# Opening the gate and up products with half units, and spreading the norm and weight work over three engines

## The edit

Gate and up of units 0 to 7 are each done as two half units of 256 columns: first the eight halves of pair 0, which need only the `xn_lo` of pair 0, then (from m = -8) the eight halves of pair 1; units 8 and on are whole. Down starts at m = 0 as before. The two batches of a pair's norm statistics move from DVE to ACT for the first norm of pairs 2 to 7 and the second norm of pairs 2, 4 and 6 (two passes with `accum_out`). The shift (minus mean times inverse deviation) moves from DVE to POOL. POOL makes the low parts of weight blocks 0 to 4, 11, 12, 18 and 19, DVE the others. The steps of pair 2 are moved to other places, and the buffer of hidden units has 8 places in place of 7.

```diff
-POOL_LOW = 6
+POOL_LOWS = (0, 1, 2, 3, 4, 11, 12, 18, 19)
...
+OPEN = 8
 LEAD = 6
-HRING = 7
+HRING = 8
...
-        def pair_at(m, first, second):
+        def pair_at(m, two, even, odd):
             for p in range(PAIR, NP):
-                if base(p // 2) + (second if p % 2 else first) == m:
+                step = two if p == PAIR else odd if p % 2 else even
+                if step is not None and base(p // 2) + step == m:
                     return p
             return None
 
+
         def routed_at(m, off):
             at = m - off + LEAD
-            return at // NJ if at % NJ == 0 and 0 <= at // NJ < NG else None
+            return at // NJ if at % NJ == 0 and 0 < at // NJ < NG else None
 
         def wait_low(eng, j):
-            if j < POOL_LOW:
-                eng.wait_ge(wl_pool, j + 1)
+            pool_made = sum(i <= j for i in POOL_LOWS)
+            if j in POOL_LOWS:
+                eng.wait_ge(wl_pool, pool_made)
             else:
-                eng.wait_ge(wl_dve, j - POOL_LOW + 1)
+                eng.wait_ge(wl_dve, j + 1 - pool_made)
+
+
+
+        def projection(n, half):
+            return n if n < OPEN and half == 0 else n + OPEN
+
+        def projected_at(m):
+
+            if m < 0:
+                return m + OPEN, 1
+            return (m + LEAD, None) if OPEN <= m + LEAD < NU else None
+
+        def columns(half):
+            return slice(0, GTOK) if half is None else slice(half * PTOK, (half + 1) * PTOK)
+
+        def width(half):
+            return GTOK if half is None else PTOK
...
+        def act_stats(act, ch, src, p, tot, less, dev, ready):
+            for i in range(PAIR):
+                last = nc.scalar.activation(unread[:, i, :], src[:, i, :], ACT.Identity, accum_out=tot[:, p, i, :])
+            ch.link(last)
+            ch.link(nc.scalar.activation(less[:, p], tot[:, p], ACT.Copy, scale=-1.0 / C))
+            for i in range(PAIR):
+                last = nc.scalar.activation(unread[:, i, :], src[:, i, :], ACT.Square, bias=less[:, p, i, :],
+                                            accum_out=dev[:, p, i, :])
+            ch.link(last)
+            nc.scalar.sem_inc(ready, 1)
+
+        def act_stats1(act, ch, p):
+            act.wait_ge(x_loaded[p], 16)
+            act_stats(act, ch, x_nat[:, p % XRING], p, tot1, less1, dev1, var1_ready)
+
+        def act_stats2(act, ch, p):
+            act.wait_ge(nat_ready, p + 1)
+            act_stats(act, ch, tail_at(p).rearrange("p (s c) -> p s c", c=C), p, tot2, less2, dev2, var2_ready)
...
-        def act_silu(act, n):
-            act.wait_ge(gate_done, n + 1)
+        def act_silu(act, n, half):
+            e = projection(n, half)
+            act.wait_ge(gate_done, e + 1)
             if n >= HRING:
                 act.wait_ge(hl_ready, n - HRING + 1)
-            nc.scalar.activation(hidden[:, n % HRING, :], ps_gate[:, n % 2, :], ACT.Silu,
+            nc.scalar.activation(hidden[:, n % HRING, columns(half)], ps_gate[:, e % 2, 0:width(half)], ACT.Silu,
...
+            act_stats1(act, ch, 2)
+            act_stats1(act, ch, 3)
+            act_norm1(act, 2)
+            act_norm1(act, 3)
+            weight_high(act, 4)
             act_norm2(act, 0)
+            act_exp(act, 2)
             act_x_high(act, 0)
-            weight_high(act, 4)
+            weight_high(act, 5)
+            act_silu(act, 0, 0)
+            weight_high(act, 6)
+            act_silu(act, 1, 0)
+            weight_high(act, 7)
+            act_silu(act, 2, 0)
+            act_silu(act, 3, 0)
             act_norm2(act, 1)
-            act_norm1(act, 2)
+            act_silu(act, 4, 0)
             act_x_high(act, 1)
-            act_exp(act, 2)
-            act_norm1(act, 3)
-            weight_high(act, 5)
-            for m in range(-LEAD, NU):
+            act_silu(act, 5, 0)
+            act_silu(act, 6, 0)
+            act_silu(act, 7, 0)
+            act_route_exp(act, 0)
...
-        def pool_rsqrt(pool, ve, rs, p, ready, done):
+        def pool_rsqrt(pool, ch, p, ve, rs, less, nm, ready, done, dev=None, fold=1.0):
             pool.wait_ge(ready, p + 1)
-            nc.gpsimd.tensor_tensor(rs[:, p], ve[:, p], halfpow[:].unsqueeze(2), ALU.pow).then_inc(done, 1)
+            if dev is not None:
+                ch.link(nc.gpsimd.tensor_scalar(ve[:, p], dev[:, p], C * EPS, fold / C, ALU.add, ALU.mult))
+            ch.link(nc.gpsimd.tensor_tensor(rs[:, p], ve[:, p], halfpow[:].unsqueeze(2), ALU.pow))
+            nc.gpsimd.tensor_tensor(nm[:, p], less[:, p], rs[:, p], ALU.mult).then_inc(done, 1)
+
+        def pool_scale1(pool, ch, p):
+            pool_rsqrt(pool, ch, p, ve1, rs1, less1, nm1, var1_ready, nm1_ready, dev1 if p > 1 else None)
+
+        def pool_scale2(pool, ch, p):
+            pool_rsqrt(pool, ch, p, ve2, rs2, less2, nm2, var2_ready, nm2_ready,
+                       dev2 if p > 1 and p % 2 == 0 else None,
+                       1.0 / (XSCALE * XSCALE))
...
             pool.wait_ge(sums_ready, 1)
             pool_weight_low(pool, 0)
             pool_weight_low(pool, 1)
-            pool_rsqrt(pool, ve2, rs2, 0, var2_ready, rs2_ready)
-            pool.wait_ge(sums_ready, 2)
+            pool_scale1(pool, ch, 2)
+            pool_scale1(pool, ch, 3)
+            pool_scale2(pool, ch, 0)
+            pool.wait_ge(sums_ready, 3)
             pool_weight_low(pool, 2)
+            pool.wait_ge(sums_ready, 4)
             pool_weight_low(pool, 3)
-            pool_rsqrt(pool, ve1, rs1, 2, var1_ready, rs1_ready)
-            pool_rsqrt(pool, ve2, rs2, 1, var2_ready, rs2_ready)
-            pool_rsqrt(pool, ve1, rs1, 3, var1_ready, rs1_ready)
+            pool.wait_ge(x2_ready, 2)
             pool_weight_low(pool, 4)
-            pool_weight_low(pool, 5)
-            for m in range(-LEAD, NU):
-                if (p := pair_at(m, -3, -2)) is not None and p > 3:
-                    pool_rsqrt(pool, ve1, rs1, p, var1_ready, rs1_ready)
-                if (p := pair_at(m, 10, 19)) is not None:
-                    pool_rsqrt(pool, ve2, rs2, p, var2_ready, rs2_ready)
+            pool_scale2(pool, ch, 1)
+            for m in range(-OPEN, NU):
+                if (p := pair_at(m, None, -3, -2)) is not None and p > 3:
+                    pool_scale1(pool, ch, p)
+                if (p := pair_at(m, 8, None, 15)) is not None and p < 4:
+                    pool.wait_ge(sums_ready, KH * p + 1)
+                    pool_weight_low(pool, 11 if p == 2 else 18)
+                if (p := pair_at(m, 9, None, 16)) is not None and p < 4:
+                    pool.wait_ge(sums_ready, KH * p + 2)
+                    pool_weight_low(pool, 12 if p == 2 else 19)
+                if (p := pair_at(m, 12, 10, 19)) is not None:
+                    pool_scale2(pool, ch, p)
...
-        def dve_shift1(dve, p):
-            dve.wait_ge(rs1_ready, p + 1)
-            nc.vector.scalar_tensor_tensor(nm1[:, p], mv1[:, p, :, 0:1], -1.0, rs1[:, p], ALU.mult,
-                                           ALU.mult).then_inc(nm1_ready, 1)
-
-        def dve_shift2(dve, p):
-            dve.wait_ge(rs2_ready, p + 1)
-            nc.vector.scalar_tensor_tensor(nm2[:, p], mv2[:, p, :, 0:1], -1.0, rs2[:, p], ALU.mult,
-                                           ALU.mult).then_inc(nm2_ready, 1)
...
+            dve_values(dve, ch, 1, 0)
+            dve_scan(dve, ch, 1, 0)
             dve_stats2(dve, ch, 0)
+            dve_values(dve, ch, 1, 1)
+            dve_scan(dve, ch, 1, 1)
             dve_sums(dve, ch, 1, 0)
             dve_sums(dve, ch, 1, 1)
-            dve_shift2(dve, 0)
-            dve_inverse(dve, ch, 0, sums_ready)
+            dve_inverse(dve, ch, 0)
+            dve_x_low(dve, 0)
             dve_inverse(dve, ch, 1)
             dve_mix(dve, ch, 0)
             dve_mix(dve, ch, 1)
             dve_residual(dve, 1)
-            dve_x_low(dve, 0)
-            dve_stats1(dve, ch, 2)
+            dve_prod(dve, 0, 0)
+            dve_prod(dve, 1, 0)
             dve_stats2(dve, ch, 1)
-            dve_shift1(dve, 2)
-            dve_shift2(dve, 1)
-            dve_stats1(dve, ch, 3)
-            dve_shift1(dve, 3)
+            dve_weight_low(dve, 5)
+            dve_prod(dve, 2, 0)
+            dve_weight_low(dve, 6)
+            dve_prod(dve, 3, 0)
+            dve_prod(dve, 4, 0)
             dve_x_low(dve, 1)
-            for m in range(-LEAD, NU):
+            dve_weight_low(dve, 7)
+            dve_prod(dve, 5, 0)
+            dve_prod(dve, 6, 0)
+            dve_route_logits(dve, ch, 0)
+            dve_values(dve, ch, 2, 0)
+            dve_values(dve, ch, 2, 1)
+            dve_prod(dve, 7, 0)
+            dve_route_weights(dve, ch, 0)
...
-        def project(n, gu, acc):
+        def project(n, half, gu, acc):
             g, j = n // NJ, n % NJ
-            tok = slice(g * GTOK, (g + 1) * GTOK)
+            tok = slice(g * GTOK + columns(half).start, g * GTOK + columns(half).stop)
             for kh in range(KH):
```

(143 more changed lines are left out.)

10 lines of the change are left out of this document (5 added, 5 removed).

## What the kernel has to compute

```python
# x, ctx: 16 batches x 128 tokens x 256 channels
x = x + tanh(g_xattn) * wkv(k=layernorm(x), v=ctx)   # a decaying softmax scan over the 128 tokens
h = layernorm(x)                                      # then a mixture of 32 experts, 8 picked per token
c = top-8 softmax weights of h @ gate_weight.T, those under 0.05 dropped, scaled to sum 1
out = x + tanh(g_ffn) * sum_e c[:, e] * ((silu(h @ Wg[e].T) * (h @ Wu[e].T)) @ Wd[e].T)   # 96 hidden each
```

## Baseline

| what | value |
|---|---|
| time, median of 3 runs (range) | 436.46 us (436.12 to 436.72) |
| the profiled execution, and its span | 437.27 us, 435.5 us |
| PE busy over the span | 396.3 us (91%) |
| DVE | 323.2 us (74%) |
| ACT | 182.5 us (42%) |
| POOL | 26.8 us (6%) |
| chain that ended last | PE 73%, DVE 22%, issue 3%, DMA 1% |

### Its profile

One profiled execution on the slowest core, in us unless ns is written; L12 is line 12 of the kernel. 1 busy time (PEld: TensorE's weight loads), 2 busy tenths in 40 slices (PEclk: granted clock), 3 DMA queues, 4 the chain that ended last, 5 costly groups with the idle time before them and its releaser, 6 DMA issues.

```text
span 435.5 us, 5334 instructions
## 1 busy us (share of the span) xinstructions
PE 396.3 (91%) x1936; PEld 186.0 (43%) x1936; DVE 323.2 (74%) x613; ACT 182.5 (42%) x310; POOL 26.8 (6%) x33
## 2 busy tenths in 40 slices
PE   1115999999999999999999999999999999999997
PEld 1012444444445444444445444444444444444442
DVE  5995599999977889787767889787756664445556
ACT  5526448364448535243248436243235323332232
POOL 2244000000011000000011000000000000000000
PEclk9999999999999999999999999999999999999999
DMA  7720154332500001000000000000000010000001
GB/s 250 259 73 37 36 177 149 110 96 87 181 2 0 2 1 48 2 0 2 0 1 2 0 17 34 2 0 0 2 0 2 0 49 2 0 2 0 2 0 48
DMA packets 11449, 18.19 MB, mean 42 GB/s; under 512 B 1184, under 2 KB 7328, under 8 KB 11424
## 3 DMA queue, kind: packets, MB, share of 16 engines
q1 hardware_dynamic: 11136, 17.83, 12.5%
q10 hardware_dynamic: 288, 0.04, 0.1%
HBM read 15.77 MB, written 2.10 MB: 41 GB/s over the span
## 4 chain that ended last, share of the span: by engine, by line
PE 73%; DVE 22%; issue 3%; DMA 1%; ACT 0%; POOL 0%; DVEq 0%; ACTq 0%
PE ps_acc L709 24%; PE ps_gate L685 23%; PE ps_up L685 23%; DVE G L446 3%; DVE w_lo L498 3%; DVE hidden L505 3%; DVE G L434 2%; DVE h_lo L358 2%; DVE G L439 2%; DVE st L396 1%; DVE G L450 1%; DVE hidden L512 1%; DMA x_nat<-in_x 1%; PE ps_h L666 1%; DVE F L427 1%
## 5 line engine op out<-in xcount | busy, mean ns | idle before, releaser
L287 ACT ACTIVATE hidden<-ps_gate 128x512 f32<-128x512 f32 x96 | 57.3, 597 | 211.0 <-PE ps_gate L685 210.9
L505 DVE TENSOR_TENSOR hidden<-hidden,ps_up 128x512 f32<-128x512 f32 x96 | 65.8, 686 | 94.7 <-PE ps_up L685 83.3
L709 PE MATMUL ps_acc<-h_hi,w_hi 128*128 128x512 f16 x192 | 72.8, 379 | 2.1 <-DVE h_lo L358 1.1
L685 PE MATMUL ps_up<-xn_hi,w_hi 128*128 128x512 f16 x192 | 73.3, 382 | 0.0
L685 PE MATMUL ps_up<-xn_lo,w_hi 128*128 128x512 f16 x192 | 73.3, 382 | 0.0
L685 PE MATMUL ps_gate<-xn_hi,w_lo 128*128 128x512 f16 x192 | 73.3, 382 | 0.0
L685 PE MATMUL ps_gate<-xn_lo,w_hi 128*128 128x512 f16 x192 | 73.3, 382 | 0.0
L685 PE MATMUL ps_gate<-xn_hi,w_hi 128*128 128x512 f16 x192 | 73.2, 381 | 0.0
L685 PE MATMUL ps_up<-xn_hi,w_lo 128*128 128x512 f16 x192 | 73.1, 381 | 0.0
L709 PE MATMUL ps_acc<-h_lo,w_hi 128*128 128x512 f16 x192 | 72.8, 379 | 0.0
L709 PE MATMUL ps_acc<-h_hi,w_lo 128*128 128x512 f16 x192 | 72.8, 379 | 0.0
(11 more groups left out here) (101 smaller groups left out, 324.9 us busy)
## 6 DMA issues: line engine op xcount, KB each, us to landing
w_stage<-in_weights SPq DMA_DIRECT2D x24, 384.0 KB, 3.1
x_nat<-in_x SPq DMA_DIRECT2D x8, 256.0 KB, 4.1
ctxT<-in_ctx SPq DMA_DIRECT2D x8, 256.0 KB, 5.2
xT<-in_xt SPq DMA_DIRECT2D x8, 256.0 KB, 5.8
out_y<-xT SPq DMA_DIRECT2D x8, 256.0 KB, 2.1
gate_w<-in_gate ACTq DMA_DIRECT2D x1, 32.0 KB, 2.8
par<-in_params ACTq DMA_DIRECT2D x1, 4.0 KB, 2.4
```

The costliest lines, as they stand in the source:

```text
L287: nc.scalar.activation(hidden[:, n % HRING, :], ps_gate[:, n % 2, :], ACT.Silu, scale=GU_UNSCALE).then_inc(silu_ready, 1)
L505: nc.vector.tensor_tensor(h, h, ps_up[:, n % 3, :], ALU.mult).then_inc(prod_ready, 1)
L685: last = nc.tensor.matmul(acc, w[:, j, col], xx[:, kh, tok], start=(kh == 0 and i == 0), stop=(kh == KH - 1 and i == 2))
L709: last = nc.tensor.matmul(ps_acc[:, m, :], w[:, j, col], h[:, n % SRING, :], start=(j == 0 and i == 0), stop=(j == NJ - 1 and i == 2), ski ...
```

## Measured

Change in run time: +0.28%.

The changed kernel takes 437.8 us (median of 13 runs, 437.19 to 438.48) where the kernel before, timed beside it, takes 436.62 us: a ratio of 1.0028, with a 95% interval of 1.0019 to 1.0036. It is slower by about a quarter of a per cent, against a forecast of 428.5 us. The profiled execution has a span of 436.2 us.

What follows compares the result with a forecast made beforehand. The prediction took PE's column work as the bound: a ceiling near 12 us from filling the opening, less 3 to 4 us given back, leaves a gain of about 8 us, so 428.5 us, range 424.5 to 433.0 us.

Steps and rivals of the forecast that it cites:

- the relief of about 7 us: On DVE: four weight blocks plus statistics and shifts of pairs 2 and 3 leave it, about 7 us, so it should follow.
- PE is nearly always busy: From the first gate matmul to the end, so the end moves with PE's column work done by a given time.
- The first half unit at about 30 us: In the opening: DVE makes pair 0's low part between its two reciprocals, so PE starts half units at about 30 us.
- the eight halves of pair 0 done at 43 us: In the opening on PE: they end some 3 us later than 40 us, which gives back 3 to 4 us.
- A gain of about 8 us: Whole kernel: what is left of a ceiling near 12 us after 3 to 4 us are given back.
- The strongest rival: Rearranged opening delays pair 1, DVE paces group 0 and PE waits for low parts: 438 us; slower had chance 0.05.

## Review

### Why the prediction was wrong

The main cause of the outcome: the change put ACT's new statistics of the next even pair ahead of the second norm of the current odd pair. PE takes that norm in program order and waited 1.96 us for it twice; behind the first wait it ran eight matmuls at half rate besides. Moving the norm ahead of the statistics, with nothing else changed and the same work on ACT, took the kernel from 437.8 to 432.1 us. That is 5.7 of the 9.3 us between the forecast of 428.5 us and the result, and it turns a kernel that is 0.3% slower than before into one that is 1.0% faster.

The step that failed first is one that the forecast didn't have: it moved 25 us of work to ACT and put its cost at nothing, with no look at what stands behind that work in ACT's order. The second is its step on DVE, that the relief of about 7 us lets DVE follow. Step by step:

- That PE is nearly always busy, so that the end moves with the column work done by a given time, held. In both traces PE goes at 3.89 us a unit between waits, and from down unit 16 on every lead or loss stayed to the end.
- The first half unit at about 30 us held (29.25 us), and so did the eight halves of pair 0 done at 43 us (43.57 us).
- A gain of about 8 us was too large. The lead was 5.4 us at down unit 15, ahead of the first bad wait. The opening did what was forecast up to 43.6 us; the lead went where the forecast said that DVE should follow. PE finished its sixteen half units at 55.4 us, and then stood for 4.5 us until hidden unit 0 had gone through DVE, ACT and DVE again (combine, high part, low part), with a weight block and a piece of the scan in between on DVE. The forecast had no such wait: before, a whole gate and up unit stood ahead of the first down product, and the change takes it away.
- The 7 us of relief were counted over the wrong stretch. DVE works without a pause of a microsecond from 55 us to the residual of pair 2, which PE's next transposes need. From its start to that residual it has 23.4 us of work, as before (23.3 us), and the residual ends at 80.2 us, where it ended at 78.0 us before. The statistics of pairs 2 and 3 that left DVE had been made at 32 to 37 us, ahead of a gap of 4.4 us in DVE's work. Of the weight blocks, three fewer in all fall to DVE and not four (18 passes before, 15 after, since block 5 came to it), and two fewer in that stretch; more high and low parts of hidden units and the values of pair 3 took their place. Just ahead of it, from 50 to 55 us, DVE stood idle for 3.7 us waiting for half units; placing work there was not tried.
- That DVE's work up to that residual sets the pace is shown by taking some away. With the norm and the chain behind the routing both put earlier, and 2.4 us of weight work left out of DVE, the residual ended 2.8 us earlier and the kernel took 429.1 us, 2.7 us less than without this (431.7 us).
- The 4.5 us wait looks like the loss and gave back little. With the chain behind the routing moved earlier it fell away and the first down product came 2.5 us sooner, but at down unit 6 the two kernels were level (83.41 and 83.34 us); added to the norm's swap it brought 0.4 us. About 1 us of this may be chance, since in those executions the half-rate stretch at 29 us was longer. With the wait left in, the same relief for DVE brought only 0.5 us (432.1 to 431.6 us), in part for the same reason. That two limits lie side by side there fits all the runs; how large each is by itself is not resolved.
- The strongest rival, DVE pacing group 0 and an end at 438 us, named the right number, by luck. DVE's pace cost at least the 2.7 us that its relief gave; the two waits for ACT, which nothing in the forecast named, cost twice that. Before, ACT was busy for 42% of the span and had 0% of the chain that ended last. Its 2.4 us of statistics in one piece, put ahead of a norm with a consumer at once behind it, made it the path.

The half rate behind waits is a cost of the waits. Filling two of them with matmuls that nobody reads kept the matmuls behind them 0.22 us apart, but the time stayed at 437.7 us: DVE took the first gain, and in the profiled execution a half-rate stretch behind another, unfilled wait took the second. The Trainium skill, "TensorE: Matmul & The Clock Gate", section "Wait — 56ns, not 53.3ns?", gives 426.7 and 215.7 ns between starts at 512 columns for the two rates; the traces agree (0.43 and 0.22 us).

What stays open: what the order behind the routing is worth by itself, and the last 0.6 us between 429.1 and 428.5 us. The 429.1 us are of a kernel that leaves work out, so it is no time that the change could have had; the fastest kernel that does all the work took 431.7 us. Moving the statistics of pairs 4 to 7 back to DVE, and the half units without the new work on ACT, were not tried.

### What to carry to other kernels

When work is moved to an engine that is idle most of the time, look at the instruction behind it in that engine's order, and at who waits for that one: 2.4 us of statistics, put at the wrong place twice on an engine 48% busy, cost 5.7 us, and swapping two steps gave them back. When an opening is filled, ask which engine has no gap between there and the first date at which the others need it, and count its relief in that stretch alone; a visible wait of the busiest engine ahead of that date may cost less than its length. Comparing the start of each unit in two traces shows in one table where a lead is made and where it is lost, provided that the slow start was equally long in both.

### What the runs showed of the hardware

- A wait of PE of 1.96 us is followed by half-rate matmuls in some executions and not in others: in the changed kernel's profile the granted clock fell behind the wait at 121 us (0.71 from 125 to 130 us) and not behind the equal one at 222 us; in that of the kernel with only the routing chain moved, it fell behind both. One such stretch costs 1.5 to 1.7 us, nearly as much as the wait (1.96 us).
- The first half-rate stretch at 29 us lasted for 14 or for 23 half matmuls (1.5 or 2.5 us lost) in kernels whose opening is the same up to there. The granted clock doesn't show it: it reads 1.00 from 28 to 34 us in all of them.
- A pass with `accum_out` on ACT has a second instruction of 0.19 us behind it (0.40 to 0.51 us for the pass over 256 columns), so that the statistics of one pair took 2.4 us on ACT, against 1.2 us on DVE before (0.76 and 0.25 us for two batches, and 0.17 us).
- A pass of DVE over 128x512 (the low part of a hidden unit) took 1.54 us in place of 0.68 us at 68 us, in both profiled kernels in which POOL's low part of a weight block (1.95 us) had begun 1 us before it; where the two began together, at 68.8 us in the changed kernel, DVE's took 0.68 us and POOL's 2.18 us. Why isn't shown.
